# Attention output normalised in transposed layout: softmax sums regrouped by DMA to 128x64, inverted and split on VectorE, spread by one bf16 product; gate columns computed with the values

### Which function is being tuned?

```python
# x: (4, 512, 256), 16 heads of 16, causal attention; 32 experts, top 4, inner size 96
def _L0_attn_ref(x, w_qkv, w_out):
    qkv = (x @ w_qkv).reshape(b, s, 3, HEADS, HEAD_DIM)
    q, k, v = qkv[:, :, 0] / scale, qkv[:, :, 1], qkv[:, :, 2]
    scores = jnp.where(causal_mask, jnp.einsum('bqhd,bkhd->bhqk', q, k), NEG)
    attn = jax.nn.softmax(scores, axis=-1)
    return jnp.einsum('bhqk,bkhd->bqhd', attn, v).reshape(b, s, HIDDEN) @ w_out
x = _layernorm(x + _L0_attn_ref(x, w_qkv, w_out))
# _L0_ffn_ref: softmax(x @ gate), top 4 of 32 experts, weights renormalised,
# (u * silu(g)) @ down of each chosen expert, weighted sum
x = _layernorm(x + _L0_ffn_ref(x, gate, gate_up, down))
```

### What was edited?

For the first 14 of the 16 quads the two transposes fall away. Value and one columns now alternate, so RAW has values in even rows and sums in odd ones. A DMA ("spread") takes the even rows straight into AT, which is already the transposed layout that "proj" wants, and a second takes one row of sums of each head into SR, 32 partitions of 64 elements for a quad. Once a batch, VectorE inverts SR (128x64) and splits the result in three bf16 parts ("recip"); DMA lays them out as 96x512 ("recout"); one bf16 product with a 0/1 matrix sums the parts and spreads each head over its 16 rows ("bring"), and VectorE multiplies AT by it. The plan puts a spread two slots behind its quad; from the last spread of a batch it counts four slots to the inversion, six to its DMA, ten and eleven to the two products, and two more to the projection. The last two quads keep the old way. The gate's 32 columns stand behind those of the values in one operand: a value unit is now one tile of 128 rows with 288 columns, four a batch in place of two of 512 columns, ScalarE copies each in two pieces, and the "xg" units are gone.

```diff
@@ -36,6 +36,7 @@
 QS_ROWS = ((0, 2, 3, 0), (1, 6, 1, 1), (3, 6, 1, 1), (5, 6, 1, 2))
 KS_ROWS = ((0, 3, 2, 1), (1, 6, 1, 0), (2, 6, 1, 0), (5, 6, 1, 0), (4, 6, 1, 2))
 QUADS = PAIRS // 2
+SPREAD = QUADS - 2
 VALUES_AT = (85, 126)
 VECTOR_FULL = (*range(17, 22), *range(24, 28))
 MAX_BANKS = (0, 1, 5)
...
@@ -84,6 +86,13 @@
             put(slot + 3, ("qkout",) + u[1:])
         elif u[0] == "sendmax":
             put(slot + 2, ("nmout",) + u[1:])
+        elif u[0] == "spread" and (u[1] % 4 == 3 or u[1] == SPREAD - 1):
+            put(slot + 4, ("recip", u[1] // 4))
+            put(slot + 6, ("recout", u[1] // 4))
+            for c in range(2 if u[1] % 4 == 3 else 1):
+                put(slot + 10 + c, ("bring", u[1] // 4, c))
+        elif u[0] == "bring" and u[2]:
+            put(slot + 2, ("proj", u[1], 0))
         elif u[0] == "norm" and u[2] % 2:
             put(slot + 3, ("att", u[1], u[2] // 2))
         elif u[0] == "att" and u[2]:
@@ -91,6 +100,8 @@
         elif u[0] == "proj" and u[2] < 3:
             put(slot + (1 if u[1] >= B - 2 else 2), ("proj", u[1], u[2] + 1))
         elif u[0] == "proj":
+            if u[1] < B - 1:
+                put(slot + 1, ("spread", 4 * u[1] + 4))
             drain = u[1] == B - 2
             put(slot + 1, ("dev", u[1]))
             for n, step in enumerate(("fix", "find", "mark")):
...
@@ -127,13 +138,13 @@
         if b == 0:
             for m in (0, 2):
                 plan += [(kind, 0, m) for kind in ("qk", "resid", "part", "qkout")]
-            plan += [("load", 0), ("v", 0, 0), ("v", 0, 1)]
+            plan += [("load", 0), *[("v", 0, q) for q in range(4)]]
             for m in (1, 3):
                 plan += [(kind, 0, m) for kind in ("qk", "resid", "part", "qkout")]
         else:
             first = 5 * max(8 * b - 12, 0)
-            for c in range(2 if b > 1 else 0):
-                put(VALUES_AT[b - 2] + 2 * c, ("v", b, c))
+            for q in range(4 if b > 1 else 0):
+                put(VALUES_AT[b - 2] + 2 * q, ("v", b, q))
             if b == 1:
                 plan += [("qk", b, 0), ("qk", b, 2)]
                 put(0, ("resid", b, 0))
@@ -143,9 +154,8 @@
                 for n, u in enumerate((("qk", 1, 1), ("qk", 1, 3))):
                     put(4 * n + 2, ("half",) + u)
                     put(4 * n + 3, u)
-                for n, u in enumerate((("v", 1, 0), ("xg", 0), ("v", 1, 1))):
-                    put(2 * n + 12, ("half",) + u)
-                    put(2 * n + 13, u)
+                for q in range(4):
+                    put(12 + q, ("v", 1, q))
             for n, m in enumerate((0, 2, 1, 3) if b > 1 else ()):
                 put(98 + 4 * n - 8 if b == B - 1 and n >= 2 else first + 4 * n + 5, ("qk", b, m))
     put(17, ("xt", 2))
...
@@ -182,7 +190,10 @@
                 g = p // 2 - 1
                 b, n = g // 4, g % 4
                 plan.append(("pv", g, 2))
-                put(slot + 3, ("norm", b, n))
+                if g >= SPREAD:
+                    put(slot + 3, ("norm", b, n))
+                elif n or not b:
+                    put(slot + 2, ("spread", g))
                 if n == 3 and b < B - 1:
                     rows += [("rows", b, q, k) for q in range(4) for k in range(TOPK)]
             run_slot(slot, 1)
...
@@ -316,10 +327,15 @@
         PT = at("PT", [128, NPT, 5, 512], F32)
         at_at = place[0]
         AT = at("AT", [128, 2, 512], F32)
-        AN = at("AN", [128, 4, D], F32)
+        AN = at("AN", [128, 4, D // 2], F32)
         WO = at("WO", [128, 2, D + NE], F32)
         RAW = at("RAW", [128, 2, 512], F32)
         SM = at("SM", [128, 2, 16], F32)
+        SR = at("SR", [128, 64], F32)
+        PR = at("PR", [128, 3, 64], BF16)
+        RP = at("RP", [96, 512], BF16)
+        EH = at("EH", [96, 2, 128], BF16)
+        all_ones = V[1][:, 0, 0:8, :].rearrange("p h d -> p (h d)")[:, 1:256:2]
 
         place[0] = w_end
...
@@ -586,6 +606,21 @@
                                     ).then_inc(w_in, 16)
                     e.dma_start(w3[0:FF, lo:lo + n, 4 * FF:WROW],
                                 dwn[lo:lo + n].rearrange("x p n -> p x n")).then_inc(w_in, 16)
+                elif kind == "spread":
+                    g, = a
+                    b, c, r = g // 4, g // 2 % 2, g % 2
+                    e.wait_ge(raw_out, g + 1)
+                    if b:
+                        e.wait_ge(*full(("proj", b - 1, 3)))
+                    e.dma_start(SR[32 * (g % 4):32 * (g % 4) + 32, :], RAW[1:128:32, r, :]).then_inc(spread_in[r], 16)
+                    e.dma_start(AT[64 * r:64 * r + 64, c, :], RAW[0:128:2, r, :]).then_inc(spread_in[r], 16)
+                elif kind == "recout":
+                    b, = a
+                    heads = H if b < B - 1 else H // 2
+                    wait_const(e, "rp")
+                    e.wait_ge(split_out, b + 1)
+                    for n in range(3):
+                        e.dma_start(RP[32 * n:32 * n + heads, :], PR[0:8 * heads, n, :]).then_inc(recip_in, 16)
                 elif kind == "nmout":
                     s, = a
                     g, h0 = s // 2, 4 * (s % 2)
@@ -787,19 +822,14 @@
                     if kind != "half":
                         t.then_inc(done, 1)
                 elif what == "v":
-                    b, half = a
-                    if 0 in parts:
-                        wait_misc(e, whole)
+                    b, q = a
+                    wait_misc(e, u)
                     e.wait_ge(wv_in, 16)
                     for c in range(2):
                         e.wait_ge(xt_in[b][c], 16)
-                    for q in parts:
-                        t0 = 128 * (2 * half + q)
-                        for c in range(2):
-                            t = e.matmul(PS[:, k, 256 * q:256 * q + 256], XT[:, b % 2, c, t0:t0 + 128],
-                                         WQ[:, c, 512:768], start=(c == 0), stop=(c == 1))
-                    if kind != "half":
-                        t.then_inc(done, 1)
+                        t = e.matmul(PS[:, k, 0:VG], XT[:, b % 2, c, 128 * q:128 * q + 128],
+                                     WQ[:, c, 2 * D:2 * D + VG], start=(c == 0), stop=(c == 1))
+                    t.then_inc(done, 1)
                 elif kind == "max":
                     i, n = a
                     if (i, n) == (0, 0):
@@ -855,7 +885,7 @@
                         e.wait_ge(raw_out, g)
                     for j in PV_TILES[n]:
                         w = 512 - 128 * j
-                        e.wait_ge(*free(("v", b, j // 2)))
+                        e.wait_ge(*free(("v", b, j)))
                         for h in range(4):
                             p, o = 2 * g + h // 2, h % 2
                             piece, c0 = ((o, 0), (2 + o, 0), (4, 256 * o), (2 + o, 384))[j]
@@ -865,6 +895,12 @@
                                          PT[:, p % NPT, piece, c0:c0 + w], start=(j == 0), stop=(j == 2))
                     if n == 2:
                         t.then_inc(pv_full, 1)
+                elif kind == "bring":
+                    b, c = a
+                    wait_misc(e, u)
+                    wait_const(e, "eh")
+                    e.wait_ge(recip_in, 48 * (b + 1))
+                    e.matmul(PS[:, k, :], EH[:, c, :], RP[:, :], start=True, stop=True).then_inc(done, 1)
                 elif kind == "norm":
                     g = 4 * a[0] + a[1]
                     wait_misc(e, u)
@@ -879,21 +915,8 @@
                     for n in (2 * c, 2 * c + 1):
                         e.wait_ge(*free(("norm", b, n)))
                     for q in range(4):
-                        t = e.transpose(PS[:, k, 128 * q:128 * q + 128], AN[:, q, 128 * c:128 * c + 128], idf[:, :])
...
+                        t = e.transpose(PS[:, k, 128 * q:128 * q + 128], AN[:, q, :], idf[:, :])
...
-                        e.wait_ge(*free(("att", b, c)))
+                    if b == B - 1:
+                        e.wait_ge(*free(("bring", b, 0)))
+                        e.wait_ge(*free(("att", b, 1)))
+                    else:
+                        for c in range(2):
+                            e.wait_ge(*free(("bring", b, c)))
                     for c in range(2):
                         t = e.matmul(PS[:, k, 0:D + NE], AT[:, c, 128 * q:128 * q + 128], WO[:, c, :],
                                      start=(c == 0), stop=(c == 1))
...
@@ -1120,13 +1148,13 @@
                     e.wait_ge(*free(("qk", b, m)))
                     e.activation(PA[:, r, 1, :], RE[:, r, :], ACT.Copy).then_inc(part1, 1)
                 elif kind == "v":
-                    b, half = a
+                    b, q = a
                     e.wait_ge(*full(u))
                     wait_const(e, "v1")
                     wait_pv(e, 8 * (b - 1) - 1)
-                    e.activation(V[b % 2][:, 2 * half:2 * half + 2, :, 0:HD],
-                                 PS[:, k, :].rearrange("p (q h d) -> p q h d", q=2, d=HD),
```

(101 more changed lines are left out.)

14 lines of the change are left out of this document (6 added, 8 removed).

### What does the profiler show before the change?

One profiled execution on the slowest core, in us unless ns is written; L12 is line 12 of the kernel. 1 busy time (PEld: TensorE's weight loads), 2 busy tenths in 40 slices (PEclk: granted clock), 3 DMA queues, 4 the chain that ended last, 5 costly groups with the idle time before them and its releaser, 6 DMA issues.

```text
span 473.6 us, 10404 instructions
## 1 busy us (share of the span) xinstructions
PE 393.2 (83%) x2894; PEld 229.1 (48%) x2894; DVE 287.1 (61%) x1009; ACT 238.6 (50%) x534; POOL 234.7 (50%) x374
## 2 busy tenths in 40 slices
PE   6899999999999999889249949369788888888970
PEld 3336554456644565454026526246455565565420
DVE  1167869879998999989115835135344454554273
ACT  3232767674587557756112624034444454445862
POOL 5221444352268824882730246744555555555772
PEclk9979999999999999999678968659999999999986
DMA  5866657565428369838233332245543444406693
GB/s 151 273 188 206 167 153 202 159 199 172 125 57 267 106 169 243 252 116 249 103 95 92 104 108 79 108 140 150 151 128 108 120 117 141 117 2 226 248 390 137
DMA packets 54072, 74.78 MB, mean 158 GB/s; under 512 B 9843, under 2 KB 45309, under 8 KB 52481
## 3 DMA queue, kind: packets, MB, share of 16 engines
q1 hardware_dynamic: 46832, 56.93, 42.0%
q0 software_dynamic: 6912, 16.93, 9.7%
q10 hardware_dynamic: 272, 0.26, 0.2%
HBM read 46.33 MB, written 29.66 MB: 160 GB/s over the span
## 4 chain that ended last, share of the span: by engine, by line
PE 63%; DVE 11%; another core or an unknown queue 9%; issue 7%; ACT 4%; DMA 3%; POOL 0%; ACTq 0%; SPq 0%; DVEq 0%
PE PS L692 9%; PE PS L863 7%; PE PS L816 7%; PE PS L842 6%; PE PS L785 6%; PE PS L714 5%; PE PS L694 4%; PE PS L799 3%; PE PS L660 2%; PE PS L923 2%; PE PS L705 2%; PE PS L741 2%; PE PS L893 1%; DVE PS L1427 1%
## 5 line engine op out<-in xcount | busy, mean ns | idle before, releaser
L1778 POOL DMA_INDIRECT scratch_y<-Y,XG x80 | 79.7, 996 | 70.4 <-ACT Y L1072 50.6
L1134 ACT ACTIVATE PT<-PS 128x512 f32<-128x512 f32 x160 | 91.3, 596 | 41.9 <-PE PS L842 28.0
L1769 POOL DMA_INDIRECT scratch_slots<-XP,RI x64 | 63.2, 987 | 60.5 <-DVE XP L1363 34.6
L1750 POOL TENSOR_SCALAR_AFFINE_SELECT PT<-PT 128x256 f32<-128x256 f32 (+1 forms) x140 | 50.1, 367 | 71.0 <-ACT PT L1134 69.1
L1427 DVE CUSTOM_DVE_ANT_0 PS<-PS,mneg 128x512 f32<-128x512 f32 (+1 forms) x138 | 67.6, 533 | 16.0 <-PE PS L816 15.7
L842 PE MATMUL PS<-QS,KS 98*128 98x512 bf16 (+3 forms) x256 | 61.7, 303 | 12.7 <-issue 12.2
L692 PE MATMUL PS<-W,XGT 128*64 x320 | 64.7, 348 | 8.7 <-DVE WG L1284 6.0
L1348 DVE SCALAR_TENSOR_TENSOR HH<-PS,XG,SG 128x96 f32<-128x96 f32 x80 | 24.5, 316 | 75.4 <-ACT SG L1056 58.2
L694 PE MATMUL PS<-WG,XGT 128*64 128x192 f32 x320 | 64.8, 349 | 0.0
L816 PE MATMUL PS<-KS,QS 96*128 96x512 bf16 (+3 forms) x256 | 61.9, 303 | 2.8 <-DMA KS<-scratch_qk 1.3
L714 PE MATMUL PS<-W,HT 96*64 x160 | 43.6, 396 | 14.0 <-ACT HT L1063 12.7
(11 more groups left out here) (235 smaller groups left out, 703.5 us busy)
## 6 DMA issues: line engine op xcount, KB each, us to landing
XG<-scratch_slots SPq DMA_DIRECT2D x160, 65.0 KB
scratch_qk<-PA SPq DMA_DIRECT2D x14, 384.0 KB
W<-in_gate_up_dram SPq DMA_DIRECT2D x16, 288.0 KB
KS<-scratch_qk SPq DMA_DIRECT2D x32, 128.0 KB, 3.9
YL<-scratch_y SPq DMA_DIRECT2D x8, 512.0 KB, 6.8
QS<-scratch_qk SPq DMA_DIRECT2D x8, 384.0 KB, 4.1
QS<-scratch_qk SPq DMA_DIRECT2D x24, 128.0 KB, 3.8
W<-in_down_dram SPq DMA_DIRECT2D x8, 288.0 KB
```

The lines of the kernel that those rows point to most:

```text
L1134: e.activation(PT[:, p % NPT, n, :], PS[:, 2 + (rank[u] - 1) % 2, :], ACT.Exp).then_inc(st_exp, 1)
L1750: e.affine_select(out=d, in_=d, compare_op=ALU.is_ge, fill=0.0, base=0, pattern=[[0, 1 if n < 2 else 2], [1, 128]], channel_multiplier=-1) ...
L1769: e.indirect_dma_start(out=XS[:, :], out_offset=bass.IndirectOffsetOnAxis(ap=RI[:, b % 2, TOPK * q + n:TOPK * q + n + 1], axis=0), in_=XP[ ...
L1778: e.indirect_dma_start(out=YK[:, :], out_offset=bass.IndirectOffsetOnAxis(ap=XG[:, j % NXG, D + 1:D + 2].bitcast(I32), axis=0), in_=Y[:, j ...
```

### What were the times without the change?

| | |
|---|---|
| time, median of 3 runs | 479.2 us (478.22 to 480.72) |
| profiled execution: its time, its span | 475.35 us, 473.6 us |
| TensorE busy | 393.2 us, 83% of the span, mean granted clock 0.933 |
| VectorE, ScalarE, GpSimd busy | 287.1, 238.6, 234.7 us |
| chain that ended last | TensorE 63%, VectorE 11%, "another core or an unknown queue" 9%, issue 7% |
| bf16 product of 512 columns (line 816, mean of all widths) | 303 ns |

### Did it help?

Run time went up by 2.3%.

The changed kernel is slower. Its median is 489.44 us (484.11 to 494.26), against 477.37 us (474.31 to 480.72) for the kernel before on the same chips: a ratio of 1.023, with a 95% interval of 1.0181 to 1.0278. The loss is clear of the noise; whether it is above 2% the interval leaves open. Ratios and intervals in this document leave out executions more than 1.5% above the quickest of the same kernel, so they can differ a little from the quotient of the medians. The profiled executions took 484.76 us after (span 482.7) and 475.35 us before (span 473.6); that of the kernel after is among its quickest.

A forecast was written before the change was run, and what follows sets the result against it. TensorE was taken to set the pace for most of 60 to 220 us, VectorE close behind. Of 12.2 us less on TensorE, 3 us and another 2 us were given up, leaving 7 us less: 472 us, range 466 to 480.

The forecast's parts named there:

- the DMA steps have slots enough: New transfers between producer and consumer in the plan: slots suffice, and no time was charged for them.
- batch 2 is projected some 6 slots later: Projection of batch 2 in the plan: noted as some 6 slots later, with no cost in the main sum.
- 12.2 us less on TensorE: Transposes and gate units gone, wider value tiles and bf16 products added: TensorE's net work falls by 12.2 us.
- VectorE's 4.8 us for seven multiplications: VectorE's new multiplications of 128x512: 7 at 0.69 us, adding 4.8 us.
- five small steps: VectorE's new small steps, done four times: some 4 to 5 us in all, estimated from the short reciprocal's 0.25 us.
- the coupling of the two engines: TensorE and VectorE, nearly equally loaded, wait for each other: 3 us lost in 180 to 220 us, 2 us elsewhere.
- The rival of the prediction: SyncE's new waits delay maxima and operands, 1 us a batch; batch 2's scatter in the drain, 7 us: 483 us; slower 0.13.

### Why was the prediction wrong?

**The main cause.** The prediction was 472 us, 7 us less than before; measured were 489.44 us against 477.37. The step that failed is that the DMA steps have slots enough (places in the plan between a producer and its consumer), so that they cost nothing. They haven't. The softmax sums now go through two sets of transfers inside on-chip memory on the way to the projection, and VectorE and TensorE wait for them in the order of their programs, ahead of work that was ready. With the same forty transfers made, but not waited for by VectorE and TensorE, the kernel took 478.81 us, 1.006 times the kernel before, where the full change stood at 1.023: the waits of VectorE and TensorE cost 1.7%, some 8 us, the largest term of the loss. The traces agree with 8.4 us: from the first to the fourteenth copy of a quad's product the changed kernel takes 163.24 us, and 154.83 without the waits.

**Where the slots were too few.** At two places. In batch 0 the transfer of the inverted sums, split in three bf16 parts, was first issued at 100.32 us and the bf16 product could start at 105.18: three issues in 1.91 us and 2.95 us from the end of the last one to the product make 4.9 us, and the slots between them gave less. TensorE stood 1.71 us, and the quad took 14.56 us instead of the 11.11 that it took with no transfers. In batch 1 the last quad lay copied in RAW at 145.2 us, but SyncE was in a row of eleven other issues and came to them at 150.61. VectorE stood 3.21 us at the inversion, TensorE 4.42 us for the maximum behind it, and the quad took 15.58 us instead of 11.51. That SyncE's queue caused this wait is borne out by the kernel that issues the new transfers from ScalarE's queue: there the spread left at 149.68 us, 0.8 us after the copy, VectorE did not wait, and the quad took 11.65 us. The inversion reads only the sums (8 KB), but it waits for both transfers of the spread, also for the 128 KB of values; what a wait for the sums alone would have saved no run shows. At both places TensorE then ran for a while at the lower of its clock levels (granted 0.88 and 0.92 in these quads, and products of 512 columns took 0.63 and 0.61 us instead of 0.38). In batch 0 this made the wait cost more than its own length: the quad grew by 3.45 us, 1.71 of waiting and 1.74 of longer busy time. In batch 1 it grew by 4.07 us, less than the wait. The Trainium skill, "TensorE: Matmul & The Clock Gate", says under "Architectural detail: the array is 16× 32×32, not 1× 128×128" and in its spec table that VectorE's queue is strictly first in, first out; the trace agrees, as the maximum could not overtake the 3.21 us of waiting.

**The later projection was a cost, not a remark.** The prediction noted that batch 2 is projected some 6 slots later and charged nothing for it. Moving only that in the kernel before (projections of batches 0 to 2 six slots later) made it 1.019 times as long [1.0146, 1.0235]. Inside the changed kernel without transfers, bringing inversion and projections back to their old slots brought 476.60 us to 470.25, ratios of 0.998 and 0.989: 0.9%, some 4.5 us, and 5.3 us in the traces from the first to the fourteenth copy. It shows as idle time of TensorE (13.65 us against 9.23); which wait carries it was not followed further, nor why it costs twice as much in the kernel before.

**The work saved was about right, its worth a little less.** The forecast was 12.2 us less on TensorE. With the transfers gone and the projections back within a slot of their old places, TensorE was busy for 381.2 us instead of 393.2; the same instructions with the later projections took 387.5 us at a slightly lower clock (0.929 instead of 0.937), so busy time bears the forecast out only within some 6 us. VectorE's 4.8 us for seven multiplications came as forecast; its five small steps take 1.5 to 2.2 us a batch, 7 us in all instead of the 4 to 5 estimated. The forecast let 5 us of the 12.2 go to the coupling of the two engines and kept 7; measured, 5.2 us were kept (0.989). Little of it comes from the stretch of the transposes: in the two traces, 6.6 us apart, the first quad's product is copied 3.5 us earlier (62.87 us instead of 66.41, with the gate units gone and a granted clock of 1.00 instead of 0.95 up to there), while from the first to the fourteenth copy only 1.15 us are gained (149.53 us instead of 150.68), with 5.0 us less work on TensorE and 3.8 us more idle time.

**The rival of the prediction was nearer in time, but had another mechanism.** It had SyncE's queue holding back maxima and operands behind its new waits, and the row scatter of batch 2 pushed into the drain, and came to 483 us. It named the right queue, but the trace shows it the other way round: the new transfers stood behind SyncE's other issues, and VectorE and TensorE waited for them, while from 62 to 225 us none of TensorE's waits that the profile lists was for a transfer of operands or maxima. Where the transfers were issued from ScalarE's queue instead, the kernel took 494.59 us, 1.036 times the kernel before: in batch 0 ScalarE was held 1.95 us by three issues, and TensorE's waits for the split were 4.4 us in all; the larger part of the further loss came after the fourteenth copy (264.9 us to the end instead of 257.3) and is not explained. The Trainium skill, "DMA: Bandwidth & Descriptors", section "Rules for kernel authors", says that spreading transfers over issuing engines brings no bandwidth and saves sequencer issue time only; no run here shows the bandwidth, but the split came no sooner (6.4 us from the first issue to the product instead of 4.9), and the issue time fell on the engine that was chosen. Nor did the drain grow: from the fourteenth copy to VectorE's step behind the last projection it was 41.25 us before and 40.9 us after. Row indices of batch 2 came at 234.91 us instead of 219.38, but the end didn't move by that.

**The account, by the ratios.** Waits in order +1.7% (8 us), issue and traffic +0.8% (3.6 us, the least certain term), later placement +0.9% (4.5 us), work saved -1.1% (5.3 us): +2.3%, the measured 1.023. The sum meets it by construction, since each term is the difference of two neighbouring ratios (1.023, 1.006, 0.998, 0.989, 1); it divides the loss and does not check it. The ratios are uncertain by 0.3 to 0.6% to either side. The value units with the gate columns take no part in the loss: with them as before and only the spread new, the kernel took 489.25 us, 1.025 times the kernel before.

**What stays open.** The variants without attention output route rows otherwise, and from batch 3's row indices to the end they take 208.1 to 211.1 us, against 206.9 before and 208.1 after; the terms of the account are uncertain by one to four microseconds for that. And in the drain ScalarE stands although the product that it is to copy has ended: before the sixteenth copy 5.2 us in the kernel before, 4.6 us after (the copy at 250.60 us, its product ended at 246.0), and 15.1 us where the new transfers came from ScalarE's queue, while GpSimd scatters rows. The cause was not found. It doesn't bear on the difference of before and after, but it does on that of the kernel with ScalarE's queue.

### What carries over to other kernels?

A step that goes through memory on its way from one engine to another is priced by its whole chain, from the first issue to the consumer (here 4.9 us for three pieces of 16 KB), plus what the issuing queue may have in front of it, and the slots between producer and consumer must hold that sum where the queue is fullest, not where it is on average. Before work is taken off a busy engine by such a chain, ask which ready work stands behind the wait in the consumer's program: here an estimated 12 us saved on TensorE were worth 5, and the waits took 8. The Trainium skill, "DMA: Bandwidth & Descriptors", section "Rules for kernel authors", advises issuing a transfer early and waiting for it late; here the waits were placed late by count of slots, and at two of the places still not late enough.

### What did the runs show of the hardware that was not expected?

- Three times in the kernel after an engine waited for transfers of 8 to 128 KB from one on-chip tile to another. From the end of the last issue to the first use they took 2.31 and 2.15 us (8 KB and 128 KB together, in batches 0 and 1) and 2.95 us (three of 16 KB); three of 16 KB from ScalarE's queue took 4.44 and 3.22 us. An issue took some 0.6 us on SyncE (0.91 and 1.26 us for two of them behind a long row of loads), and mostly 0.5 to 0.65 us on ScalarE. The Trainium skill, "DMA: Bandwidth & Descriptors", section "Latency and other measured facts", speaks of a fixed cost of about 2 us; these rows, which hold all up to the consumer's first instruction, are 0.15 to 2.4 us above it.
- Idle times of 1.71 and 4.42 us on TensorE were followed by work at the lower clock level, the first only after 1.2 us of products at the full one: a quad of 14.56 us at a granted 0.88, and one of 15.58 us at 0.92, where the same quads with no waits ran at 1.00. An idle time of 1.59 us in the kernel that issues from ScalarE's queue was not followed by a fall: the products of 512 columns behind it took 0.38 us.
- Forty such transfers that VectorE and TensorE don't wait for lengthened the stretch by nothing that the trace shows (154.83 us against 154.80), and the kernel by some 0.8% by the ratios (1.006 against 0.998), whose intervals only just part.
